# A transformer block on 8 cores: half 1's LayerNorm on VectorE, late loads spread, ten dummy products, new orders

### What is the reference?

```python
x = L0_attn_inputs                              # [4, 1024, 256] f32, 16 heads of 16
x = x + LN(attention(LN(x)))                    # causal softmax, biases, W_o
x = x + LN(ffn(LN(x)))                          # silu(x @ wg.T) * (x @ wu.T) @ wd.T, hidden 768
# LN(x) = (x - mean) / sqrt(var + 1e-5), without gain; wg, wu, wd are int32 / 127
```

### What was edited?

Half 1's LayerNorm 1 is applied by VectorE as (x - mean) * rstd, as half 0's is, so that it has no shift (-mean * rstd). The load of the rows for the residual is in two, behind the shift DMAs 6 and 7 of half 1; W_o and its bias are loaded behind shift DMA 1 of half 1. V's bias comes with K's and Q's in one load. The dummy products before the first score product are ten in place of eight. Some durations in the planner are new, and the urgencies are all set anew, so that the order of the tasks changes on every engine.

```diff
-WARM_BETWEEN = (1, 4, 8, 3, 2)
+WARM_BETWEEN = (1, 4, 10, 3, 2)
...
 def shifted(k, X):
-    return (k == "ln1") == (X == 1) or k == "ln2"
+    return k == "ln2" or k != "ln1" and X == 0
...
-            if X:
-                add(("ln1_norm", *k), "scalar", 1000, ("ln1_scale", *k), ("ln1_norm", X, 0) if i else None)
-            else:
-                add(("ln1_norm", *k), "vector", 660, ("ln1_scale", *k), ("ln1_norm", X, 0) if i else None)
+            add(("ln1_norm", *k), "vector", 660, ("ln1_scale", *k), ("ln1_norm", X, 0) if i else None)
...
-    add(("bo_hi",), "scalar", 500, ("x1_load", 1))
+    add(("bo_hi",), "scalar", 500, ("wo_load",))
-    add(("wo_hi",), "scalar", 585, ("x1_load", 1))
+    add(("wo_hi",), "scalar", 585, ("wo_load",))
...
-        add((f"max{X}", *k), "tensor", width * 0.42 + 10, ...
+        add((f"max{X}", *k), "tensor", width * 0.42 + 28, ...
-        add(("st", *u), "tensor", 230, ...
+        add(("st", *u), "tensor", 250, ...
...
-    add(("x1_load", 0), "sync", 500, ("ones",), *[x for x in t if x[:2] == ("stack", 0)], wire=2000)
-    add(("x1_load", 1), "sync", 1700, ("x1_load", 0), wire=900)
+    add(("wo_load",), "sync", 1050, LATE_BEHIND[0], wire=1300)
+    for X in range(HALVES):
+        add(("x1_load", X), "sync", 500, LATE_BEHIND[1 + X], wire=1300)
...
-        add(("attn", X), "tensor", 1960, ...
+        add(("attn", X), "tensor", 1800, ...
-            add(("gu", X, n), "tensor", 1030 * size, ...
+            add(("gu", X, n), "tensor", 970 * size, ...
-    add(("warm", 2), "tensor", 216 * WARM_BETWEEN[2], ("T", 1, 1))
+    add(("warm", 2), "tensor", 1296, ("T", 1, 1))
...
-LANDING = {..., "x1_load": 1800, "w_load": 1800, "stack": 1250, "shift": 950, "store": 1350}
+LANDING = {..., "x1_load": 1800, "wo_load": 1800, "w_load": 1800, "stack": 1450, "shift": 1300, "store": 1350}
+LATE_BEHIND = (("shift", 1, 1), ("shift", 1, 6), ("shift", 1, 7))
 URGENCY = {
...
-        bqk_sb = sb("bqk_sb", [2, DT], F32)
+        bqk_sb = sb("bqk_sb", [3, DT], F32)
-        bv_sb = sb("bv_sb", [DT], F32)
...
-                elif kind == "x1_load" and a[0] == 0:
-                    sp.dma_start(x1[:].rearrange("p x t d -> p (x t) d"), x_own_in.rearrange("(t p) d -> p t d", p=P))\
-                      .then_inc(x1_loaded, 16)
                 elif kind == "x1_load":
+                    X, = a
+                    sp.dma_start(x1[:, X], x_own_in[X * ROWS_Q:(X + 1) * ROWS_Q].rearrange("(t p) d -> p t d", p=P)).then_inc(x1_loaded[X], 16)
+                elif kind == "wo_load":
                     sp.wait_ge(zeroed, 5)
                     sp.dma_start(bo_sb[0:2 * HIGH_ROW:HIGH_ROW], bo).then_inc(late_loaded, 16)
                     sp.dma_start(wo_sb[:], wo.rearrange("(k p) n -> p k n", p=P)).then_inc(late_loaded, 16)
-                    sp.dma_start(bv_sb[:], bv).then_inc(late_loaded, 16)
...
-                elif kind == "ln1_norm":
-                    X, i = a
-                    act.wait_ge(scales_done["ln1", X, i], 1)
-                    for t in range(2 * i, 2 * i + 2):
-                        nc.scalar.activation(x_in[:, X, t], x_in[:, X, t], ACT.Identity, **ln_scalars("ln1", X, t)).then_inc(xh_done[X], 1)
```

More of the change, by code:

```diff
@@ L191, in tasks @@
             k = (X, i)
-            add(("ln1_stat", *k), "vector", 1050 if X == 0 else 1110, ("x_load", X, i), ("ln1_stat", X, 0) if i else None)
+            add(("ln1_stat", *k), "vector", 1050, ("x_load", X, i), ("ln1_stat", X, 0) if i else None)
             add(("ln1_scale", *k), "gpsimd", (1200 if shifted("ln1", X) else 800) if X else 680, ("ln1_stat", *k), ("ln1_scale", X, 0) if i else None)
-            if X:
-                add(("ln1_norm", *k), "scalar", 1000, ("ln1_scale", *k), ("ln1_norm", X, 0) if i else None)
-            else:
-                add(("ln1_norm", *k), "vector", 660, ("ln1_scale", *k), ("ln1_norm", X, 0) if i else None)
+            add(("ln1_norm", *k), "vector", 660, ("ln1_scale", *k), ("ln1_norm", X, 0) if i else None)
         for i in range(2):
@@ L238, in tasks @@
         at = MAX_LIST.index(k)
-        add((f"max{X}", *k), "tensor", width * 0.42 + 10, *[s for x in range(X + 1) for s in t if s[:3] == ("stack", x, h // MH)],
+        add((f"max{X}", *k), "tensor", width * 0.42 + 28, *[s for x in range(X + 1) for s in t if s[:3] == ("stack", x, h // MH)],
             max_task(*MAX_LIST[at - 1]) if at else None, max_task(*MAX_LIST[at - MAX_AHEAD], "_read") if at >= MAX_AHEAD else None)
@@ L254, in tasks @@
         reused = before(quads, (X, g, q), QUADS if q != "B" else 2)
-        add(("st", *u), "tensor", 230, ("shift", X, batch_of(*u)), ("st", *UNITS[n - 1]) if n else ("ones",),
+        add(("st", *u), "tensor", 250, ("shift", X, batch_of(*u)), ("st", *UNITS[n - 1]) if n else ("ones",),
             ("exp", *UNITS[n - ST_AHEAD]) if n >= ST_AHEAD else None)
@@ L291, in tasks @@
             add(("wvt", X, k), "tensor", 320, ("norm_out", X, (k + 1) * GROUPS // DT - 1))
-            add(("wvt_out", X, k), "scalar", 285, ("wvt", X, k), ("attn", was) if X else None, ("x1_load", 1))
+            add(("wvt_out", X, k), "scalar", 285, ("wvt", X, k), ("attn", was) if X else None)
             add(("wvt_low", X, k), "vector", 345, ("wvt_out", X, k))
-        add(("attn", X), "tensor", 1960, *[(name, X, k) for k in range(DT) for name in ("wvt_out", "wvt_low")], ("bo_lo",), ("wo_lo",))
+        add(("attn", X), "tensor", 1800, *[(name, X, k) for k in range(DT) for name in ("wvt_out", "wvt_low")], ("bo_lo",), ("wo_lo",))
         for k, source in (("ln2", "attn"), ("ln3", "ln2_norm" if last else "ln2_add"), ("ln4", "down2")):
@@ L300, in tasks @@
                 if last:
-                    add((k + "_norm", X, i), "vector", 510 if k == "ln2" else 480 if k != "ln3" else 340, (k + "_scale", X, i), ("x1_load", 0))
+                    add((k + "_norm", X, i), "vector", 510 if k == "ln2" else 480 if k != "ln3" else 340, (k + "_scale", X, i), ("x1_load", X))
                     if k == "ln4":
@@ L306, in tasks @@
                     if k != "ln3":
-                        add((k + "_add", X, i), "gpsimd", 715, (k + "_norm", X, i), ("x1_load", 0))
+                        add((k + "_add", X, i), "gpsimd", 715, (k + "_norm", X, i), ("x1_load", X))
             if k != "ln3":
@@ L318, in tasks @@
             two = PIECE_LIST[no - 2] if no >= 2 else None
-            add(("gu", X, n), "tensor", 1030 * size, ("xt_hi", X), ("xt_lo", X), ("wide_known",), ("w_conv", 3), prev and ("gu", *prev))
+            add(("gu", X, n), "tensor", 970 * size, ("xt_hi", X), ("xt_lo", X), ("wide_known",), ("w_conv", 3), prev and ("gu", *prev))
             add(("silu", X, n), "scalar", 215 * size + 60, ("gu", X, n), two and ("prod", *two), ("table",))
@@ L426 @@
 HOP = {("tensor", "scalar"): 200, ("tensor", "vector"): 200, ("vector", "tensor"): 240, ("scalar", "tensor"): 220}
-LANDING = {"x_load": 1900, "wp_load": 1900, "small": 1900, "ones": 1300, "x1_load": 1800, "w_load": 1800, "stack": 1250, "shift": 950, "store": 1350}
+LANDING = {"x_load": 1900, "wp_load": 1900, "small": 1900, "ones": 1300, "x1_load": 1800, "wo_load": 1800, "w_load": 1800, "stack": 1450, "shift": 1300, "store": 1350}
 EARLY = {("T_lo", "KQ"): 800, ("KQ", "KQ_p0"): (740, 0), ("w_split", "KQ"): 400, (("w_high", 1), "KQ"): 1200, (("w_split", 1), "KQ"): 1500,
@@ L439 @@
[L439 to L450, removed]
@@ L451 @@
-    ("KQ_p1", 1, 1): 40880, ("KQ_p2", 1, 1): 218, ("stack", 1, 1, 1, 1): -68720, ("stack", 1, 1, 2, 0): 212, ("stack", 1, 1, 2, 1):
-    117, ("V", 1): 654, ("V_out", 1): 35, "bo_hi": -13708, "bo_lo": -1339, "wo_hi": -1859, "wo_lo": -7623, ("max0_read", 0, 0):
[10 rows of a table removed]
-    ("turn_out", 0, 0): 6580, ("shift", 0, 0): -30248, ("split", 0, 1): 1922, ("turn", 0, 1): 18679, ("shift", 0, 1): 43947,
-    ("split", 0, 2): 582, ("turn", 0, 2): 1760, ("turn_out", 0, 2): -11108, ("split", 0, 3): -57378, ("turn", 0, 3): -895,
@@ L465 @@
[L465 to L468, removed]
@@ L469 @@
-    ("turn_out", 1, 4): -17863, ("shift", 1, 4): 53906, ("split", 1, 5): 4786, ("turn", 1, 5): 714, ("turn_out", 1, 5): 710,
-    ("shift", 1, 5): 16454, ("split", 1, 6): -2513, ("turn_out", 1, 6): 1284, ("shift", 1, 6): -27448, ("turn", 1, 7): 10541,
-    ("turn_out", 1, 7): 34, ("shift", 1, 7): -25810, ("split", 1, 8): 29851, ("turn", 1, 8): -218, ("turn_out", 1, 8): 33253,
[4 rows of a table removed]
-    3595, ("pv", 1, 1): 90, ("mask", 1, 2): -21750, ("pv", 1, 2): -16069, ("mask", 1, 3): 44513, ("pv_out", 0, 0): -38136, ("norm",
@@ L477 @@
-    0, 0): 162561, ("pv_out", 0, 1): -466, ("norm", 0, 1): -46063, ("norm_out", 0, 1): -2122, ("pv_out", 0, 2): -1177, ("norm", 0,
-    2): -3911, ("norm_out", 0, 2): 31808, ("pv_out", 0, 3): -3580, ("norm", 0, 3): 1612, ("norm_out", 0, 3): 4417, ("pv_out", 1, 0):
-    547, ("norm", 1, 0): -59, ("pv_out", 1, 1): -29483, ("norm", 1, 1): -10, ("norm_out", 1, 1): -3212, ("pv_out", 1, 2): -3329,
```

(78 more changed lines are left out.)

11 lines of the change are left out of this document (removed), and 47 rows, old and new, of the table URGENCY.

### Where does the old version spend its time?

The page is one execution under the profiler, slowest core; times in us unless marked ns, Lnnn a source line. Parts: engine busy times, 40 slices in busy tenths (PEclk is TensorE's granted clock), DMA queues, the critical chain, the costliest instruction groups (busy, mean ns, idle before and its releaser), DMA issues.

```text
span 126.2 us, 3270 instructions; the slowest of 8 cores (123.0 to 126.2 us)
## 1 busy us (share of the span) xinstructions
PE 111.8 (89%) x1041; PEld 76.5 (61%) x1041; DVE 90.5 (72%) x257; ACT 83.3 (66%) x171; POOL 66.4 (53%) x170
## 2 busy tenths in 40 slices
PE   1999983989898998999999999999999799999910
PEld 0358951966554545656654455664856499999800
DVE  2788934547997799897859999773545589527872
ACT  4066794225956846698999995999999505636600
POOL 7555999633999594653410720361287046640950
PEclk9999999689999999999999999999999999999985
DMA  2964987760454544304125030300000000000022
GB/s 69 240 157 141 202 217 195 212 186 4 126 143 114 147 113 120 126 5 133 39 89 167 5 126 0 89 1 1 8 0 0 0 5 5 0 5 0 0 88 83
DMA packets 11648, 10.61 MB, mean 84 GB/s; under 512 B 1871, under 2 KB 11438, under 8 KB 11630
## 3 DMA queue, kind: packets, MB, share of 16 engines
q1 hardware_dynamic: 11246, 9.59, 28.2%
q0 software_dynamic: 384, 0.79, 2.2%
HBM read 4.99 MB, written 0.52 MB: 44 GB/s over the span
## 4 chain that ended last, share of the span: by engine, by line
PE 60%; DMA 10%; DVE 9%; ACT 7%; issue 5%; POOL 5%; SPq 3%; DVEq 1%; ACTq 0%
PE psum L1404 13%; PE psum L1363 12%; PE psum L1383 11%; PE psum L1296 11%; PE psum L1285 7%; DMA x_in<-in_x_keys 5%; ACT probs L1171 4%; DMA q_stack<-part_q 3%; POOL q_stack L750 2%; POOL rstd L835 2%; DVE junk L1002 2%; DVE stats L931 2%; PE psum L1412 1%; DMA q_stack<-max_t 1%; PE psum L1434 1%
## 5 line engine op out<-in xcount | busy, mean ns | idle before, releaser
L1002 DVE CUSTOM_DVE_ANT_0 junk<-psum,mask 128x256 bf16<-128x256 f32 (+1 forms) x64 | 49.2, 819 | 10.7 <-PE psum L1363 7.8
L1171 ACT ACTIVATE probs<-psum 128x512 f32<-128x512 f32 x64 | 34.8, 630 | 5.2 <-PE psum L1383 5.1
L1363 PE MATMUL psum<-k_stack,q_stack 96*128 96x512 bf16 (+1 forms) x96 | 24.2, 346 | 2.4 <-DMA q_stack<-part_q 1.9
L1383 PE MATMUL psum<-q_stack,k_stack 99*128 99x256 bf16 (+3 forms) x192 | 23.3, 247 | 1.6 <-DMA q_stack<-max_t 0.8
L1383 PEld LDWEIGHTS psum<-q_stack,k_stack 99*128 99x128 bf16 x192 | 14.5, 97 | 11.3 <-DVE row_max L1002 2.6
L835 POOL TENSOR_TENSOR rstd<-moments,neg_half 128x1 f32<-128x1 f32 (+1 forms) x16 | 10.7, 667 | 18.1 <-DVE moments L935 18.0
L1404 PE MATMUL psum<-probs,v_all 128*32 128x256 f32 (+2 forms) x320 | 16.9, 341 | 0.0
L884 POOL CAST max_part<-row_max 128x4 bf16<-128x4 f32 (+2 forms) x14 | 2.6, 188 | 20.7 <-DVE row_max L1002 20.7
L1404 PEld LDWEIGHTS psum<-probs,v_all 128*32 128x32 f32 x320 | 9.0, 109 | 6.9 <-issue 2.3
L900 POOL TENSOR_SCALAR_AFFINE_SELECT probs<-probs 128x256 f32<-128x256 f32 x24 | 9.2, 416 | 6.4 <-ACT probs L1171 6.3
L1363 PEld LDWEIGHTS psum<-k_stack,q_stack 96*128 96x128 bf16 x96 | 7.5, 97 | 7.8 <-issue 2.8
(11 more groups left out here) (147 smaller groups left out, 225.8 us busy)
## 6 DMA issues: line engine op xcount, KB each, us to landing
k_stack<-part_k SPq DMA_DIRECT2D x24, 128.0 KB, 2.4
x_in<-in_x_keys SPq DMA_DIRECT2D x4, 256.0 KB, 5.0
q_stack<-part_q POOLq DMA_DIRECT2D x12, 64.0 KB, 3.3
q_stack<-part_q SPq DMA_DIRECT2D x12, 64.0 KB, 2.1
w_int<-in_wg SPq DMA_DIRECT2D x4, 192.0 KB, 2.8
w_int<-in_wu SPq DMA_DIRECT2D x4, 192.0 KB, 2.5
w_int<-in_wd SPq DMA_DIRECT2D x6, 128.0 KB, 2.4
x<-in_x_own SPq DMA_DIRECT2D x1, 512.0 KB, 5.3
```

The lines of the kernel that those rows point to most:

```text
L1002: nc.vector.tensor_tensor_reduce(out=junk[:, at % 2, 0:n], in0=scores, in1=mask[:, S - n:], scale=1.0, scalar=MASKED, op0=ALU.add, op1=ALU ...
L1171: nc.scalar.activation(prob_unit(X, g, q, hh)[:, 0:columns(X, q)], banks("st", *a)[0][:, 0:columns(X, q)], ACT.Exp, scale=HD ** -0.5)\
L1363: ins = nc.tensor.matmul(bank[half][:, 0:width], q_stack[0:TERM_ROWS, X, h, t * P:(t + 1) * P], k_stack[0:TERM_ROWS, half, h, 0:width], st ...
L1383: ins = nc.tensor.matmul(to[:, at:at + n], k_stack[0:SCORE_ROWS, j // KT, g * GROUP + h, (j % KT) * P:(j % KT + 1) * P], q_stack[0:SCORE_R ...
```

### How fast was the old version?

| what | us |
|---|---|
| median of 3 runs (127.16 to 128.23) | 128.01 |
| profiled execution, time of the run | 128.01 |
| its span, slowest core (the 8 cores: 123.0 to 126.2) | 126.2 |
| busy in the slowest core: PE, DVE, ACT, POOL | 111.8, 90.5, 83.3, 66.4 |
| DVE busy in 34 to 85 us | 44.3 of 51.0 |
| one normalisation of LayerNorm 1, 128x256: half 0 on DVE (L946), half 1 on ACT (L1120) | 0.41, 0.59 |
| POOL's shift (L840) for half 1, twice | 0.20, 0.19 |

### Did it help?

Change in run time: -3.0%.

| | before | after |
|---|---|---|
| median of 4 runs, us | 128.12 (127.16 to 128.34) | 124.28 (123.54 to 126.07) |
| profiled execution: time, slowest core's span | 128.01, 126.2 | 123.54, 121.8 |
| spans of the 8 cores: median, range | 123.95, 123.0 to 126.2 | 121.25, 120.7 to 121.8 |
| busy in the slowest core: PE, DVE, ACT, POOL | 111.8, 90.5, 83.3, 66.4 | 110.6, 91.1, 80.9, 64.8 |

The ratio is 0.9695, with a 95% interval of 0.9635 to 0.9755: 3.8 us faster. The first view is that of the cores of after, which answers to the earlier trace rows.

The account below looks back on a forecast made before the run. Bound by the hand-over from projections to scores, then DVE and PE together. Gains of 1.5 (clock) and 0.5 us (POOL), less 0.6 (ACT) and 0.2 us (DVE), make 1.2: 128.0 - 1.2 = 126.8 us, range 125.0 to 128.7.

Parts of the forecast that it names:

- the widest unknown: How the new task orders fall out over the long middle of the kernel; no size was given in the sum.
- The clock, 1.5 us: V of half 1, slowest core: two more dummies shorten PE's idle time, the clock holds in most runs, 1.5 us gained.
- POOL's shift in front of the q_stack transfers, 0.5 us: Half 1's LayerNorm without its shift takes two POOL operations and their waits from before the q_stack transfers: 0.5 us gained.
- W_o's conversion meets a full ACT, 0.6 us lost: With W_o loaded late, its conversion on ACT meets an engine already full: 0.6 us given back.
- DVE's four normalisations, 0.2 us lost: Four normalisations cost DVE 4 x 0.41 us; about 0.8 us can delay K's and Q's rests; 0.2 us given back.
- The strongest way to the other side: Gap still drops the clock, in a core carrying DVE's added 1.6 us where DVE is 87% busy: about 129.5 us.

### Why was the prediction wrong?

The main cause of the gain is the order of the tasks on the engines, with the PSUM banks that go with it. From the last row maximum on DVE to the last product with V it is 10.85 in place of 11.99 us, and from there to the last feed-forward product 22.93 in place of 23.97 us, in every core: 2.2 of 3.8 us, of which the orders account for 2.0. With the orders of before put back under all other parts, but for the late loads, the stretches were 11.99 and 23.80 us, and the profiled run took 126.65 us on a chip where the kernel before took 126.44 to 128.91 us: no gain. With the new orders but LayerNorm on ACT and eight dummies (the late loads and the merged load of the biases stayed) the kernel took 125.60 us beside 128.08 for the kernel before; its last stretch was 22.93 us, but the one from the last row maximum 11.2 us in the median core, and why not 10.85 was not followed.

The forecast was 126.8 us, range 125.0 to 128.7; measured were 124.28 us. The direction was right, and the time lay below the range.

- **The step that failed: the new orders stood in the sum with zero**, as "the widest unknown". In both stretches the profile of before had shown a price. First, ACT was busy 11.98 of the 12.00 us behind the last row maximum, while ahead of it (from 34 us on) it was busy 41.8 of 50.6 us. ACT's work between that mark and its copy of the third head group's result, behind which the last 64 products with V start, cost nearly its full time, and cost nothing ahead of the mark: two weight conversions of 0.75 us each, put off behind the mark in the changed kernel, made that stretch 1.31 us longer (10.85 to 12.16), with 0.1 us of difference in the 62 us ahead of it, and the kernel took 0.9803 of the time of before (the changed kernel 0.9695; the intervals overlap). The new orders took two copies of 0.35 us each and one to two exponentials of 0.48 us out of there. Second, the chain of waits held a test of the weights that depends on nothing late, in front of the last division on DVE; from the last product with V to the last transposition it was 2.85 us, and is 2.13 us with the test done earlier. With the test put back late in the changed kernel it was 3.15 us. That includes a wait of PE's own for the answer (0.88 us), which was not in the way before, so the run shows that a late test costs, and the two kernels show its price of 0.72 us.
- **The clock, 1.5 us.** The slowest core of before ran V of half 1 in 4.58 us at a low clock; it is 3.10 us now, so the price read for it was about right. On the path of the slowest core 1.09 us came out as a shorter stretch to the last row maximum (63.09 to 62.00 us); the median core gained 0.18 us. But this low clock comes and goes between executions of the same kernel: of 14 further runs of before, seven had no core with a mean clock under 0.982, the lowest in five runs of the changed kernel, and took 126.44 to 128.97 us, the other seven 127.76 to 129.28. Nor is the gap before the first score product the only place. In the same execution another core idled only 0.52 us there, and its clock fell later, behind a wait of 1.43 us for a shift DMA. In the changed kernel's profile no core's PE waits for more than 0.6 us at once between 18 and 50 us; in that of before every core has such a wait, the longest of each 0.67 to 1.93 us. What holds the clock in the changed kernel, the dummies or the new orders, is not shown: cores under 0.982 were there in three of five runs with before's orders and ten dummies, and in two of four with the new orders, eight dummies and LayerNorm on ACT.
- **POOL's shift in front of the q_stack transfers, 0.5 us.** The cores start at different times, so the first score product is best counted from a core's first projection product. That is 11.05 us in the median core of before and 10.45 us in the changed kernel. With the new orders but LayerNorm on ACT and eight dummies it was 10.94 us, so there the two parts bring 0.5 us. With before's orders and all other parts but the late loads it was 11.57 us: no gain, but 0.5 us lost, in cores that range from 10.70 to 12.48 us. The size was right for the new orders only, and the shift was not tried apart from the rest.
- **W_o's conversion meets a full ACT, 0.6 us lost.** It did not happen. The conversion stands ahead of the last row maximum, where ACT has room. With the loads of W_o and the residual rows back at their early place the kernel took 124.22 us (0.9655 of before): neither a gain nor a loss of the placing was seen.
- **DVE's four normalisations, 0.2 us lost.** No such loss is seen: the stretch from the first score product to the last row maximum did not get longer (62.17 to 61.99 us in the median core).
- **The strongest way to the other side**, a gap that still drops the clock in a core that also has DVE's added work, with about 129.5 us: no core of the changed kernel's profiled run shows a low clock from 15 to 115 us.

The sum for the slowest core: 1.09 us before the first score product, 1.09 to the last row maximum, 1.14 to the last product with V, 1.04 to the last feed-forward product and nothing behind it, 4.35 us of span (126.15 to 121.80). The median core gained 2.7 us, so some 1.7 us is that the slowest core of before stood farther out (2.2 us over the median core; now 0.55). It reached its first score product 1.27 us behind the median core, and then had a low clock.

What stays open: how much LayerNorm on DVE and ten dummies give together to the whole time. The kernel with the new orders but without them has a ratio of 0.9749, the changed kernel 0.9695, and the intervals overlap. Of the last stretch's 1.04 us, 0.17 us came with the old orders too (23.97 to 23.80); which of the other parts gives them was not tried. Orders and PSUM banks were always moved together.

### What carries over to other kernels?

Split the span at the point where the limiting engine changes, and read each engine's busy time on either side. Side work on the engine that limits the tail (here ACT, busy for all of 12 us) cost nearly its full time between that point and the last task that others wait for, and nothing in the stretch before. A change that only says "orders anew" deserves a term of its own from those windows. In the chain of waits, look for work that needs nothing late (a test, a register load) standing in front of work that does. Read every core, not the slowest alone: here two had a low clock, behind two different waits. And when a planner lays the orders, hold them fixed in every experiment: one changed duration made a kernel of 156.7 us.

### What did the hardware show?

The length of PE's idle time did not decide alone whether the clock fell. In the kernel before, core 6 idled 1.93 us behind eight dummies and then ran at half clock for a time (0.72 from 22 to 28 us). Core 7 of the same execution idled 0.52 us there, ran V of half 1 at full clock, and waited 1.43 us for a shift DMA, until 29.30 us; its clock fell behind that wait:

```profile
core 7: us, PE busy (x) PEld busy (x) DVE busy (x) ACT busy (x) POOL busy (x), PEclk, DMA share, GB/s
30.00:32.00 2.00, 2.00 (x12) 1.30 (x11) 1.73 (x7) 2.00 (x6) 1.08 (x1) 0.53 0.42 119
```

With before's orders, ten dummies and LayerNorm on DVE, a core idled 2.13 us behind the ten dummies and stayed at 1.00:

```profile
core 6: us, PE busy (x) PEld busy (x) DVE busy (x) ACT busy (x) POOL busy (x), PEclk, DMA share, GB/s
21.00:28.00 7.00, 6.19 (x41) 5.01 (x42) 4.56 (x20) 1.32 (x4) 3.55 (x12) 1.00 0.76 199
28.00:35.00 7.00, 6.25 (x42) 3.69 (x41) 6.19 (x26) 6.48 (x14) 5.37 (x13) 1.00 0.32 85
```

And in the kernel with the new orders, LayerNorm on ACT and eight dummies, amid the attention, a core whose PE had waited 1.05 us for a shift DMA, until 34.62 us, fell to 1.2 GHz (a granted clock of 0.50) and came back only in the window from 38 to 40 us:

```profile
core 2: us, PE busy (x) PEld busy (x) DVE busy (x) ACT busy (x) POOL busy (x), PEclk, DMA share, GB/s
34.00:36.00 2.00, 1.38 (x10) 1.02 (x11) 1.09 (x7) 1.60 (x3) 1.76 (x2) 0.73 0.29 75
36.00:38.00 2.00, 2.00 (x14) 1.42 (x12) 1.98 (x8) 1.16 (x3) 1.05 (x5) 0.50 0.72 195
38.00:40.00 2.00, 2.00 (x20) 1.16 (x22) 1.39 (x8) 1.98 (x5) 1.39 (x5) 0.92 0.37 100
```

The core's stretch from the first score product to the last row maximum was 63.70 us, beside 61.99 us in the changed kernel. The Trainium skill, "TensorE: Matmul & The Clock Gate", section "HAM oscillation — how this bites in real kernels", describes this pattern: a wait for a DMA between groups of matmuls lowers the clock, and the next group starts at half rate. These windows agree in part: the clock fell behind a wait for a DMA. But the page describes waits of some 3 to 5 us where the one here was 1.05 us, and the next group had started at full clock (0.95 from 34 to 35 us, 0.50 from 35 to 36 us).

The slowest core can be one whose start was late, without a low clock. With the test for wide weights put back, one core formed its first score product at 22.14 us and the other seven at 19.06 to 20.61, and its span was the longest by 1.4 us, though all its stretches behind were those of the others.
